# A two-layer transformer kernel: logits in four products, the first transfers in halves, no dummy products, and a new order on every engine

## The chip, the cores and the metric

The kernel runs on the 8 cores of one Trainium2 chip, four cores to a die. Every core works on two of the sixteen batches, with all weights of its own, and no core talks to another. The metric is the device time of one execution in microseconds, set by the slowest core.

Engines are named as in the profile: PE multiplies matrices (PEld is its weight load), DVE, ACT and POOL work element by element, SP issues transfers. ACT can issue transfers too. Each engine runs its own list of instructions in order and waits on semaphores.

## The reference

A batch is 256 tokens of 128 values. With `LN` for the normalisation of a token:

```python
x = x + attn_a(LN(x))              # 16 heads of 64, causal
x = x + ffn(LN(x))
n = LN(x); x = n_and_residual      # attn_b returns n + attention(n), not causal, with gelu, added to x
x = x + ffn(LN(x))

def ffn(x):                        # 16 experts of width 64, the best 2 of each token, and one shared expert
    shared = silu(x @ Sg) * (x @ Su) @ Sd
    probs = softmax(x @ Wr)
    cw = probs where it is among the token's two largest, else 0
    return shared + sum_e cw[:, e] * (silu(x @ Wg[e]) * (x @ Wu[e]) @ Wd[e])
```

All data are float32. The third line stands for `x + attn_b(LN(x))`, where `attn_b(n) = n + gelu(attention(n)) @ Wpost`.

## The kernel before, in words

A core runs eight stages: attention and experts of the first layer for its batches 0 and 1, then the second layer's. `u` counts attention and expert units (0 to 3), `n` pairs of heads (0 to 31), `h` heads (0 to 63), `k` blocks of experts (0 to 35, nine to a unit: the shared expert and eight pairs).

**Products.** Where float32 accuracy is wanted, operands are split into a high and a low part in a shorter format, `three` makes three products of them (`hi·hi`, `hi·lo`, `lo·hi`: lines 644 to 646). The first four pairs of heads (`PLAIN = 4`) are the exception: their queries and keys are single products of the unsplit weights `raw_w` with the unsplit input `xt_full` (line 690), which needs no low parts and can start as soon as the first weights are there.

**The beginning.** The first layer's weights come in six pieces of 128 rows by 512 columns (256 KB each): pieces 0 to 3 hold the queries and keys of two, two, two and two pairs of heads, pieces 4 and 5 the values. SP issues the upper half of the rows of batch 0's input, then pieces 4, 5, 3 and batch 1's input; ACT issues the lower half of the input, then pieces 0, 1, 2 (`load_piece`, line 414). The two queues are served by the same 16 DMA engines. Meanwhile PE runs 24 dummy products (`fill:24`, line 641), DVE and POOL normalise the input, PE turns it (`x_t:0`, line 666), ACT rounds the pieces (`a_hi`, line 541), makes `xt_full` (`x_full:0`, line 559) and takes queries and keys out of PSUM (`qk_hi`, line 573); DVE makes the low parts of the weights (`a_lo`, line 829). Then come the scores (line 713), their maxima with the causal mask (`max`, line 898, DVE), the exponentials (`exp`, line 584, ACT), reciprocals, scaling (POOL), the turning of the probabilities (`turn`, line 725, PE), `av` (line 739) and the output sums (`out`, line 752).

**Experts.** `logits` (six products: `three` for either of the two token tiles, 16 columns each), the softmax and choice of the best two on DVE (`router`), `cw_t`, which turns the choice, a round trip of it through DRAM that spreads it over the partitions (SP: `cw_kept`, `cw_wide`), and for each block `gate_up` (six products of 256 columns), `silu` (ACT), `hidden` (DVE), `weigh` (DVE or POOL, line 407), `down` (one product for either token tile, line 752). `down` of all nine blocks adds up in one PSUM bank, DVE adds that bank to `x` (`add`, line 920), and SP stores the batch (line 466).

**What sets the order.** The table `ORDER` holds for every engine the list of its steps, and for PE the PSUM banks that each step fills (`qk:1=1`: the pair 1 into bank 1). `each_step` goes through it. Waits follow from it: a step waits for its operands and for the last user of its bank to have been read.

## Time and profile before

| | |
|---|---|
| runs, us | 198.09, 194.96, 197.04; median 197.04 |
| the profiled execution: its time, us | 195.53 |
| the profiled execution: span of its slowest core (core 3), us | 193.7 |
| the eight cores' spans, us | 188.2 to 193.7 |
| PE busy on core 3, us (share of the span) | 184.3 (95%) |
| DVE, ACT, POOL busy, us | 146.7, 132.4, 90.2 |

The difference between 195.53 and 193.7, 1.83 us, lies outside the span. All times in traces count from the first instruction of a core. A product of unsplit float32 operands (lines 641, 666, 690, 713, 725, 739, 752) stands in the profile's counts as up to two rows; the lists of order count it once. The time is that of the slowest core, so a stage matters on the core that is late there. Busy shares say which engine has work; which wait ends last is read from the stage.

### The profile page before, as it was taken

How to read it: one execution, taken by the hardware profiler on the slowest of the kernel's cores; microseconds unless marked ns; L12 is line 12 of the kernel's file. 1: busy time of each engine (PE TensorE's matmuls, PEld its weight loads, DVE VectorE, ACT ScalarE, POOL GpSimd, SP SyncE). 2: the span in 40 equal slices, each digit the busy share in tenths (PEclk: the TensorE clock that was granted, in tenths of full speed). 3: DMA queues.
4: the chain of work that ended last, by engine and by line, in shares of the span. 5: the costliest groups of instructions: out<-in, count | busy, mean ns of one | idle time of the engine just before them, and what ended most of it. 6: DMA issues, size and time to landing. Idle time of an engine off the chain costs nothing.

```text
span 193.7 us, 4934 instructions; the slowest of 8 cores (188.2 to 193.7 us)
## 1 busy us (share of the span) xinstructions
PE 184.3 (95%) x1592; PEld 161.9 (84%) x1592; DVE 146.7 (76%) x512; ACT 132.4 (68%) x423; POOL 90.2 (47%) x135
## 2 busy tenths in 40 slices
PE   6389999999999999999999999999999999999994
PEld 6277789797897988899889897988699696999984
DVE  1135996779999967568889999999778998168562
ACT  3047999999997765403799786699998666633520
POOL 3010656744969563432008976752762960023041
PEclk9958999999999999999999999999999999999999
DMA  5820465733000006200052000000000000260350
GB/s 106 171 101 0 108 182 178 222 79 151 5 2 0 3 3 164 58 0 3 2 156 65 0 7 0 0 3 0 3 0 5 0 2 0 65 158 0 106 145 27
DMA packets 4039, 11.05 MB, mean 57 GB/s; under 512 B 752, under 2 KB 1328, under 8 KB 3888
## 3 DMA queue, kind: packets, MB, share of 16 engines
q1 hardware_dynamic: 3504, 9.91, 19.0%
q10 hardware_dynamic: 512, 0.85, 1.7%
q8 instruction: 13, 0.21, 0.4%
q14 instruction: 10, 0.08, 0.2%
HBM read 10.43 MB, written 0.33 MB: 56 GB/s over the span
## 4 chain that ended last, share of the span: by engine, by line
PE 69%; DMA 11%; issue 5%; POOL 5%; DVE 5%; ACT 2%; SPq 1%; ACTq 0%; POOLq 0%; DVEq 0%
PE bank L739 12%; PE bank L725 12%; PE bank L752 10%; PE bank L713 10%; PE bank L644 7%; PE bank L646 6%; PE bank L645 6%; DMA cw_wide<-cw_kept 5%; DMA raw_w<-in_attn_a 4%; PE bank L690 3%; POOL probs L504 2%; POOL raw_e L407 2%; DMA cw_kept<-cw_rows 2%; DVE raw_e L992 1%; PE bank L666 1%
## 5 line engine op out<-in xcount | busy, mean ns | idle before, releaser
L504 POOL TENSOR_TENSOR probs<-probs,rec 128x512 f32<-128x512 f32 x32 | 33.1, 1053 | 30.4 <-DVE rec L905 30.1
L509 POOL TENSOR_TENSOR probs<-probs,rec 128x128 f32<-128x128 f32 x64 | 32.9, 544 | 24.1 <-DVE rec L905 24.1
L912 DVE COPY probs_t<-bank 128x384 f32<-128x384 f32 (+1 forms) x64 | 38.1, 613 | 4.1 <-PE bank L725 4.1
L584 ACT ACTIVATE probs<-bank,negmax 128x256 f32<-128x256 f32 x64 | 29.7, 488 | 6.1 <-DVE negmax L890 5.9
L725 PE MATMUL bank<-ident,probs 128*128 128x128 f32 x224 | 31.7, 276 | 0.3 <-POOL probs L504 0.3
L584 ACT ACTIVATE probs<-probs,negmax 128x128 f32<-128x128 f32 x64 | 28.3, 449 | 1.5 <-DVE negmax L898 1.4
L725 PEld LDWEIGHTS bank<-ident,probs 128*128 128x128 f32 x224 | 24.9, 141 | 3.7 <-issue 1.9
L739 PE MATMUL bank<-probs_t,values 128*64 128x256 f32 (+1 forms) x256 | 26.4, 356 | 0.0
L739 PEld LDWEIGHTS bank<-probs_t,values 128*64 128x64 f32 x256 | 16.7, 137 | 8.1 <-issue 0.8
L890 DVE TENSOR_REDUCE negmax<-bank 128x2 f32<-128x512 f32 x32 | 21.1, 681 | 2.4 <-PE bank L713 2.3
L898 DVE CUSTOM_DVE_ANT_0 probs<-bank,masks 128x128 f32<-128x128 f32 x64 | 19.4, 349 | 4.2 <-issue 2.1
L644 PE MATMUL bank<-xt_hi,e_hi 128*128 128x256 f32 x72 | 21.4, 298 | 0.0
L407 POOL TENSOR_TENSOR raw_e<-cw_wide,raw_e 128x256 f32<-128x256 f32 x16 | 12.5, 784 | 18.8 <-DMA cw_wide<-cw_kept 12.0
L626 ACT ACTIVATE silu_s<-bank 128x256 f32<-128x256 f32 x31 | 11.0, 385 | 14.0 <-PE bank L646 8.4
L646 PE MATMUL bank<-xt_hi,e_lo 128*128 128x256 f32 x72 | 20.3, 281 | 0.0
L645 PE MATMUL bank<-xt_lo,e_hi 128*128 128x256 f32 x72 | 20.2, 281 | 0.0
L752 PE MATMUL bank<-raw_e 128*128 128x128 f32 x144 | 18.9, 279 | 0.4 <-POOL raw_e L407 0.4
L752 PEld LDWEIGHTS bank<-raw_e 128*128 128x128 f32 x144 | 17.3, 191 | 1.1 <-POOL raw_e L407 1.0
L644 PE MATMUL bank<-xt_hi,w_hi 128*128 128x256 f32 x56 | 17.2, 308 | 0.0
L992 DVE TENSOR_TENSOR raw_e<-bank,silu_s 128x256 f32<-128x256 f32 x31 | 12.4, 417 | 5.5 <-ACT silu_s L626 4.3
L752 PE MATMUL bank<-raw_o,cat 128*128 128x128 f32 x128 | 16.0, 275 | 0.0
L645 PE MATMUL bank<-xt_lo,w_hi 128*128 128x256 f32 x56 | 15.8, 281 | 0.0
(104 smaller groups left out, 427.7 us busy)
## 6 DMA issues: line engine op xcount, KB each, us to landing
cw_wide<-cw_kept SPq DMA_DIRECT2D x16, 256.0 KB, 4.6
raw_w<-in_attn_b SPq DMA_DIRECT2D x3, 512.0 KB, 4.3
raw_e<-in_experts SPq DMA_DIRECT2D x1, 1152.0 KB, 5.6
raw_w<-in_attn_a SPq DMA_DIRECT2D x3, 256.0 KB, 8.1
raw_w<-in_attn_a ACTq DMA_DIRECT2D x3, 256.0 KB, 8.5
raw_e<-in_experts SPq DMA_DIRECT2D x1, 576.0 KB, 3.7
raw_o<-in_attn_a SPq DMA_DIRECT2D x1, 512.0 KB, 4.8
raw_o<-in_attn_b SPq DMA_DIRECT2D x1, 512.0 KB, 4.7
```

The source lines that it names most:

```text
L504: last = eng.tensor_tensor(probs[:, h % PROBS, :, :], probs[:, h % PROBS, :, :], rec[:, h % PROBS, :].unsqueeze(2).to_broadcast([P, TILES, ...
L509: last = eng.tensor_tensor(part, part, rec[:, h % PROBS, t:t + 1].to_broadcast([P, (t + 1) * P]), ALU.mult)
L584: last = eng.activation(probs[:, h % PROBS, t, 0:keys], scored, ACT.Exp, scale=-1.0 if causal else 1.0, bias=negmax[:, h % PROBS, t:t + 1] ...
L644: eng.matmul(dst, a_hi, b_hi, start=True, stop=False)
L645: eng.matmul(dst, a_hi, b_lo, start=False, stop=False)
L646: return eng.matmul(dst, a_lo, b_hi, start=False, stop=True)
L725: last = eng.transpose(bank_of("turn", h)[:, turned_at(not layer, k, q)], probs[:, h % PROBS, q, k * P:(k + 1) * P], ident[:, :])
L739: last = eng.matmul(bank_of("av", n)[DH * g:DH * g + DH, q0 * P:SEQ], values[:, u % 2, k, (h % HEADS) * DH:(h % HEADS + 1) * DH], probs_t[ ...
L752: made = eng.matmul(bank_of("sum", stage)[:, t * P:(t + 1) * P], parts[:, t * P:(t + 1) * P], weights, start=first and t == 0, stop=last, ...
L890: last = eng.tensor_reduce(negmax[:, h % PROBS, :], bank[:, :].rearrange("p (t k) -> p t k", t=TILES), AX.X, ALU.max, negate=True)
L898: last = eng.tensor_tensor_reduce(probs[:, h % PROBS, t, 0:keys], bank[:, t * SEQ:t * SEQ + keys], masks[:, SEQ - keys:SEQ], -SCALE, -NEG, ...
L912: eng.tensor_copy(probs_t[:, h % TURNS, 0:cols], bank_of("turn", h)[:, 0:cols]).then_inc(turn_taken, 1)
```

## The change

Five things are changed.

1. `logits`: the high and low part of the router's weights stand side by side in one tile of 32 columns (`r_parts`). For each token tile one product of `xt_hi` with both and one of `xt_lo` with the high part: four products in place of six. The two halves of 16 columns are added by a new DVE step, `router` part 8, which writes `shifted` in SBUF; the parts after it read that instead of PSUM.
2. The first input and all six pieces are issued as halves of 64 rows, the upper half by SP, the lower by ACT, on both in the order input, 0, 1, 4, 5, 2, 3. Every piece's semaphore is waited for at 32 instead of 16.
3. `fill` is gone from PE's list.
4. In the last stage some blocks' `down` are cut by token tile (`down_a`, `down_b`, the second with a bank of its own), with an addition (`add_a`, `add_b`) and a store of 64 KB for each tile.
5. All of `ORDER` is new.

```diff
-        r_hi = sb("r_hi", [P, EXPERTS], F32R)
-        r_lo = sb("r_lo", [P, EXPERTS], F32R)
+        r_parts = sb("r_parts", [P, 2 * EXPERTS], F32R)
+        r_hi, r_lo = r_parts[:, 0:EXPERTS], r_parts[:, EXPERTS:2 * EXPERTS]
...
-        def load_piece(eng, j):
-            eng.dma_start(piece(raw_w, j), piece(attn_a, j)).then_inc(loaded_a[j], 16)
+        UPPER, LOWER = slice(0, DH), slice(DH, P)
+
+        def load_first(eng, rows):
+            eng.dma_start(x_flat[rows, 0:TILES * P], x_in[0, rows, :]).then_inc(loaded_x[0], 16)
+            for j in (0, 1, 4, 5, 2, 3):
+                cols = slice(j * 512, (j + 1) * 512)
+                eng.dma_start(raw_w[rows, cols], attn_a[rows, cols]).then_inc(loaded_a[j], 16)
...
-            eng.dma_start(x_flat[0:DH, 0:TILES * P], x_in[0, 0:DH, :]).then_inc(loaded_x[0], 16)
-            for j in (4, 5, 3):
-                load_piece(eng, j)
+            load_first(eng, UPPER)
             eng.dma_start(x_flat[:, TILES * P:2 * TILES * P], x_in[1]).then_inc(loaded_x[1], 16)
...
-            for b in range(BATCH):
-                eng.wait_ge(added, COUNT["add", STAGES - BATCH + b])
-                eng.dma_start(out[b], x_flat[:, b * TILES * P:(b + 1) * TILES * P]).then_inc(stored, 16)
-            eng.wait_ge(stored, 16 * BATCH)
+            ends = [step for step in STEPS["dve"] if step[0] in ("add", "add_a", "add_b") and step[1] >= STAGES - BATCH]
+            for name, stage in ends:
+                b, first, count = stage % BATCH, int(name == "add_b"), TILES if name == "add" else 1
+                eng.wait_ge({"add": added, "add_a": added_a, "add_b": added_b}[name], COUNT[name, stage])
+                eng.dma_start(out[b, :, first * P:(first + count) * P],
+                              x_flat[:, (b * TILES + first) * P:(b * TILES + first + count) * P]).then_inc(stored, 16)
+            eng.wait_ge(stored, 16 * len(ends))
...
-            eng.dma_start(x_flat[DH:P, 0:TILES * P], x_in[0, DH:P, :]).then_inc(loaded_x[0], 16)
-            for j in (0, 1, 2):
-                load_piece(eng, j)
+            load_first(eng, LOWER)
...
                 for t in range(TILES):
-                    tok = slice(t * P, (t + 1) * P)
-                    last = three(bank_of("logits", u)[:, t * EXPERTS:(t + 1) * EXPERTS], xt_hi[:, stage % 2, tok],
-                                 xt_lo[:, stage % 2, tok], r_hi[:, :], r_lo[:, :])
+                    tok, at = slice(t * P, (t + 1) * P), 2 * t * EXPERTS
+                    eng.matmul(bank_of("logits", u)[:, at:at + 2 * EXPERTS], xt_hi[:, stage % 2, tok], r_parts[:, :],
+                               start=True, stop=False, skip_group_check=True)
+                    last = eng.matmul(bank_of("logits", u)[:, at:at + EXPERTS], xt_lo[:, stage % 2, tok], r_hi,
+                                      start=False, stop=True, skip_group_check=True)
...
+            def down_a(k):
+                hidden_ready(k)
+                add_to_sum(("down_a", k), hid[:, k % HID, :], raw_e[:, 2, k % FBLOCKS, :], [0]).then_inc(down_a_made, 1)
+
+            def down_b(k):
+                hidden_ready(k)
+                add_to_sum(("down_b", k), hid[:, k % HID, :], raw_e[:, 2, k % FBLOCKS, :], [1]).then_inc(down_b_made, 1)
...
+            def add_a(stage):
+                eng.wait_ge(down_a_made, COUNT[SUMS["sum", stage][-1]])
...
+                dst = batch_tiles(stage)[:, 0, :]
+                eng.tensor_tensor(dst, dst, bank_of("sum", stage)[:, 0:P], ALU.add).then_inc(added_a, 1)
...
+                if part == 8:
+                    eng.wait_ge(logits_made, COUNT["logits", u])
+                    eng.tensor_reduce(shifted, lg, AX.X, ALU.add).then_inc(logits_summed, 1)
...
-        fill:24 x_t:0=0 qk:1=1 qk:0=2 qk:3=3 qk:2=4 scores:0=5,6 scores:1=7,0 scores:2=1,2 scores:3=4,5 v:1=3 qk:4=6
+        x_t:0=0 qk:0=1 qk:2=2 qk:1=3 scores:0=4,5 scores:2=6,7 scores:1=0,1 qk:3=2 v:3=3 x_t:1=4 qk:4=5 qk:5=0 qk:7=7
```

**The first products on PE.** `bank0`, `bank1` and so on are PSUM banks, `loaded_a0` and `loaded_a1` the semaphores of pieces 0 and 1. Before:

```order
L641 MATMUL bank7<-ident 128x128 x23
L666 MATMUL bank0<-ident,xn 128x128 [waits norm_done]
L690 MATMUL bank1<-silu_s,raw_w 128x256 [waits loaded_a0,x_full_done]
L690 MATMUL bank2<-silu_s,raw_w 128x256 [waits loaded_a0,x_full_done]
L690 MATMUL bank3<-silu_s,raw_w 128x256 [waits loaded_a1,x_full_done]
L690 MATMUL bank4<-silu_s,raw_w 128x256 [waits loaded_a1,x_full_done]
```

After (the scores, line 738, take the queries and keys of pair 0 out of `cw_wide`):

```order
L691 MATMUL bank0<-ident,xn 128x128 [waits norm_done,consts]
L715 MATMUL bank1<-silu_s,raw_w 128x256 [waits loaded_a0,x_full_done]
L715 MATMUL bank2<-silu_s,raw_w 128x256 [waits loaded_a1,x_full_done]
L715 MATMUL bank3<-silu_s,raw_w 128x256 [waits loaded_a0,x_full_done]
L738 MATMUL bank4<-cw_wide 128x128 [waits qk_hi_done]
```

The dummy products are gone, and the scores of the first pair stand behind three pairs of queries and keys instead of four.

**The same place on ACT.** `w_hi0` is the rounded first layer's weights, `silu_s` holds `xt_full`, `cw_wide` the queries and keys. Before:

```order
L414 DMA raw_w<-in_attn_a 128x512 x3
L537 ACT_TABLE_LOAD
L541 ACTIVATE w_hi0<-raw_w 128x512 [waits loaded_a0]
L559 ACTIVATE silu_s<-bank0 128x256 [waits turned_x]
L541 ACTIVATE w_hi0<-raw_w 128x512 [waits loaded_a4]
L573 ACTIVATE cw_wide<-bank1 128x512 [waits qk_made]
L541 ACTIVATE w_hi0<-raw_w 128x512 [waits loaded_a5]
```

After:

```order
L438 DMA raw_w<-in_attn_a 64x512 x6
L561 ACT_TABLE_LOAD
L565 ACTIVATE w_hi<-raw_w 128x512 [waits loaded_a0]
L583 ACTIVATE silu_s<-bank 128x256 [waits turned_x]
L565 ACTIVATE w_hi<-raw_w 128x512 [waits loaded_a4]
L565 ACTIVATE w_hi<-raw_w 128x512 [waits loaded_a5]
L565 ACTIVATE w_hi<-raw_w 128x512 [waits loaded_a1]
L597 ACTIVATE cw_wide<-bank 128x512 [waits qk_made]
```

The first queries and keys are taken behind the rounding of pieces 4, 5 and 1, before it behind that of piece 4 alone.

**The last products on PE**, `raw_e` holding the hidden values and the down weights. Before:

```order
L646 MATMUL bank0<-xt_hi,e_lo 128x256
L752 MATMUL bank5<-raw_e 128x128 x16
```

After:

```order
L671 MATMUL bank1<-xt_hi,e_lo 128x256
L778 MATMUL bank3<-raw_e 128x128 x2
L778 MATMUL bank7<-raw_e 128x128
L778 MATMUL bank0<-raw_e 128x128 x2
...
L778 MATMUL bank0<-raw_e 128x128 x3
L778 MATMUL bank7<-raw_e 128x128 x2
```

Tile a adds up in bank 0 and tile b in bank 7; the last two products belong to tile b.

## Rows read from the trace of the kernel before

**Rows 1.** The cores, two of eight: span and mean clock.

```profile
core 0: 188.6 us, clock 1.000
...
core 3: 193.7 us, clock 0.981
```

**Rows 2.** Stretches of core 3: length, busy of each engine, clock, DMA share, GB/s.

```profile
20.46:60.00 39.54, 39.48 (x351) 33.92 (x351) 34.29 (x168) 38.61 (x138) 26.87 (x53) 1.00 0.38 114
60.00:120.00 60.00, 59.19 (x542) 52.89 (x539) 51.40 (x167) 38.37 (x126) 30.03 (x39) 1.00 0.15 37
```

**Rows 3.** Timeline of PE on core 3: start, length, line, idle before.

```profile
1.53 4.74 PE L641 MATMUL bank<-ident 128*128 128x128 f32 x24 [1.53 <-POOL minus_half L480]
...
10.28 6.38 PE L690 MATMUL bank<-silu_s,raw_w 128*128 128x256 f32 x16 [3.79 <-ACT silu_s L559]
16.60 2.89 PE L713 MATMUL bank<-cw_wide 64*128 64x128 f32 x32
...
22.34 0.28 PE L644 MATMUL bank<-xt_hi,w_hi 128*128 128x256 f32 x1
```

**Rows 4.** The same on core 0.

```profile
7.58 3.72 PE L690 MATMUL bank<-silu_s,raw_w 128*128 128x256 f32 x16 [0.47 <-ACT silu_s L559]
```

**Rows 5.** Short stretches of core 3; the clock follows the five busy times.

```profile
15.00:15.50 0.50, 0.50 (x2) 0.39 (x2) 0.25 (x1) 0.50 (x2) 0.00 (x0) 0.50 0.00 0
16.00:16.50 0.50, 0.50 (x4) 0.24 (x2) 0.00 (x0) 0.00 (x0) 0.00 (x0) 1.00 0.00 0
```

**Rows 6.** Short stretches of core 6.

```profile
9.00:9.50 0.50, 0.02 (x1) 0.02 (x1) 0.00 (x0) 0.50 (x3) 0.00 (x0) 1.00 0.80 274
12.50:13.00 0.50, 0.50 (x3) 0.38 (x2) 0.00 (x0) 0.00 (x0) 0.00 (x0) 0.50 0.00 0
13.00:13.50 0.50, 0.50 (x4) 0.45 (x3) 0.00 (x0) 0.30 (x1) 0.00 (x0) 0.97 0.00 0
```

**Rows 7.** Timeline of ACT and DVE on core 3.

```profile
9.33 0.63 ACT L541 ACTIVATE w_hi<-raw_w 128x512 fp32r<-128x512 f32 x1 [4.78 <-DMA raw_w<-in_attn_a]
...
12.39 0.60 ACT L573 ACTIVATE cw_wide<-bank 128x512 f32<-128x512 f32 x1 [1.37 <-PE bank L690]
...
15.25 0.69 DVE L829 TENSOR_TENSOR w_lo<-raw_w,w_hi 128x512 fp32r<-128x512 f32 x1 [3.09 <-ACT w_hi L541]
...
17.57 0.29 DVE L898 CUSTOM_DVE_ANT_0 probs<-bank,masks 128x128 f32<-128x128 f32 x1 [1.63 <-PE bank L713]
...
17.79 0.42 DVE L898 CUSTOM_DVE_ANT_0 probs<-bank,masks 128x256 f32<-128x256 f32 x1
```

**Rows 8.** ACT's transfers on core 3: the input's half, issued at 0.74 us, to landing.

```profile
x<-in_x ACTq DMA_DIRECT2D x1, 64.0 KB, 2.5
```

**Rows 9.** ACT's pieces 0, 1, 2 on core 3, issued 1.35 to 2.6 us, to landing.

```profile
raw_w<-in_attn_a ACTq DMA_DIRECT2D x1, 256.0 KB, 8.0
...
raw_w<-in_attn_a ACTq DMA_DIRECT2D x1, 256.0 KB, 8.5
...
raw_w<-in_attn_a ACTq DMA_DIRECT2D x1, 256.0 KB, 9.4
```

**Rows 10.** Timeline of PE on core 3: the first two of the logits' products.

```profile
62.79 0.25 PE L644 MATMUL bank<-r_hi,xt_hi 128*128 128x16 f32 x1
62.89 0.26 PE L645 MATMUL bank<-r_lo,xt_hi 128*128 128x16 f32 x1
```

**Rows 11.** Groups by shape, core 3: a DVE reduction in the router.

```profile
L932 DVE TENSOR_REDUCE top<-bank 128x2 f32<-128x32 f32 x4 | 0.7, 180 | 0.2
```

**Rows 12.** The end of core 3: last products, last addition, last store to landing.

```profile
186.93 4.18 PE L752 MATMUL bank<-raw_e 128*128 128x128 f32 x32 [0.25 <-POOL raw_e L407]
...
191.14 0.42 DVE L920 TENSOR_TENSOR x<-x,bank 128x256 f32<-128x256 f32 x1 [1.39 <-PE bank L752]
...
out_x<-x SPq DMA_DIRECT2D x1, 128.0 KB, 1.8
```

**Rows 13.** SP's last transfer of the beginning on core 3: its issue.

```profile
2.88 2.62 SPq L428 DMA_DIRECT2D x<-in_x  x1
```

More of the change, by code:

```diff
@@ L158, with sum_of @@
         COUNT[name, i] = counted[kind]
+def sum_of(name, i):
+    if name == "out":
+        return "sum", attention_stage(i // PAIRS)
+    return "sum_b" if name == "down_b" else "sum", expert_stage(i // FBLOCKS)
+ADDING = ("out", "down", "down_a", "down_b")
 BANK, BEFORE, last_user = {}, {}, {}
@@ L914, in add @@
             def add(stage):
-                last = SUMS[stage][-1]
+                last = SUMS["sum", stage][-1]
                 eng.wait_ge(out_made if last[0] == "out" else down_made, COUNT[last])
```

240 lines of the change are left out of this document (130 added, 110 removed).

## The prediction

> **What bounds the kernel now.** I read the cores first, then the stretches, then the beginning, then the end.
>
> The cores do not agree: core 0 needs 188.6 us and core 3 193.7, at a mean clock of 1.000 and 0.981 [rows 1]. The slowest sets the time, so the 5.1 us between them are what a change can reach without speeding up any stage. From 20 us on PE is busy nearly all the time (39.48 of 39.54 us, then 59.19 of 60), with ACT at 38.61 of 39.54 beside it until 60 us [rows 2]. There is no wait to remove there: every product costs its time, and up to 60 us an ACT step does too.
>
> The 5.1 us arise before 20 us. PE begins the first queries and keys at 10.28 us on core 3 after an idle 3.79 us, and at 7.58 on core 0 [rows 3, 4]: 2.7 us. The eight products take 6.38 us there and 3.72 here: another 2.7 us, because core 3's clock is at half (0.50, the 1.2 GHz level) until after 15 us and at full (2.4 GHz) by 16 [rows 5]. Behind that the two cores do the same work, and the 5.4 us reach the end as 5.1.
>
> What PE waited for is a transfer. ACT got piece 0 at 9.33 us, rounded it, then made the input that the products read [rows 7]. In ACT's queue on core 3 the input's half (64 KB) was complete at 0.74 + 2.5 = 3.2 us, and the three pieces at about 9.3, 10.6 and 12.0 [rows 8, 9]: that is, 64, 320, 576 and 832 KB into the queue.
>
> **The change part by part.** The sum is made for core 3 and against the profiled execution's 195.53 us.
>
> *Dummy products.* They run from 1.53 to 6.3 us on core 3 [rows 3], while PE has nothing else to do. They cost the path nothing, and on core 3 they bought nothing: the clock is at half when it counts [rows 5]. On core 0 they did buy a full clock [rows 4]: without them its four pairs would take up to 6.4 us instead of 3.7. The Trainium skill ("TensorE: Matmul & The Clock Gate", "Why this matters for your kernels") advises warming the engine with products first. The rows agree for core 0 and disagree for core 3, and by that rule only the fast cores get slower. Core 0 plus 2.7 us is 191.3 and, with the savings below, 190.2; core 3 stays the slowest, so the term is 0 for the time.
>
> *Transfers in halves.* Now both queues carry a half of everything in the order 0, 1, 4, 5, 2, 3. Piece 0 lies 192 KB into the queue, piece 1 320, piece 4 448, piece 5 576, piece 2 704, piece 3 832. Read between the points above, they land on core 3 at about 6.3, 9.3, 9.9, 10.6, 11.3 and 12.0 us. Piece 0 gains 3 us. ACT issues three transfers more, ahead of its table load: the three of before were issued 0.6 us apart [rows 9], so three more take some 1.9 us, and if the last is held up as SP's last was on core 3 (2.62 us) [rows 13] 2 more. That ends before piece 5 is there in any case but the worst.
>
> *The order on ACT* gives most of this back. The rounding of pieces 4, 5 and 1 now stands ahead of the first taking of queries and keys, so that can't begin before piece 5 at 10.6. Each rounding takes 0.63 us and each taking 0.60 [rows 7]: piece 5 is rounded by 11.5 (a copy of the input lies between), piece 1 by 12.1, and the first pair is taken at 12.7. Before, that happened at 12.39 to 12.99 [rows 7]. So the landing that counts is piece 5's, not piece 0's.
>
> *The order on PE* makes the gain. Scores now need three pairs of queries and keys ahead of them rather than four. A pair costs 3.72/4 = 0.93 us at full clock, 6.38/4 = 1.6 at half [rows 3, 4]; a pair's scores cost 2.89/4 = 0.72 [rows 3]. PE starts at 7.3 (piece 0, its rounding, the input), and three pairs at half take it to 12.1, so it waits 0.6 us at most for ACT's 12.7. The scores begin at 12.7 instead of 16.60. The first maximum on DVE has the low part of piece 2, batch 1's statistics and the low part of piece 5 ahead of it (0.69 us each for the low parts, from 13.3 on): about 15.6, against 17.57 [rows 7]. For DVE and ACT this is 2.0 us earlier.
>
> For PE it is less. Its next steps go into banks that DVE's maxima must free, and the pair 7 needs the low part of piece 3, which DVE makes behind the maximum of head 5. Up to the maximum that frees the bank of that second step of values DVE has five at 0.29 + 0.42 = 0.7 us and two low parts at 0.69, in all 4.9 us, and the normalisation besides: some 21 us. A step of values, or a split pair, takes 0.71 us (four of them between the scores' end at 19.49 and 22.34) [rows 3]. The second step of values then ends at 21.7, and PE has done four pairs, three scores and five such steps: 3.72 + 2.16 + 3.55 = 9.4 us of full-clock work. Before, it had done as much (3.72 + 2.88 + 2.85) by 22.34. That is a gain of 0.6 us. The start's term lies between 0.6 (PE sets the end) and 2.0 (ACT and DVE set it until 60 us) [rows 2]; I take 1.3, since both are full in that stretch.
>
> *The clock in the beginning.* On core 3 it rose 5.4 us after PE began, on core 6 3.5 us after 9.48 [rows 3, 5, 6]. From 7.3 this gives 10.8 to 12.7, before the scores. The term above assumes that. If it rises only at 15.6, the scores take twice 0.72 and PE loses another 0.7.
>
> *Logits.* Eight of 24 products go. Starts are 0.11 us apart at 16 columns [rows 10]; with 32 columns a product can't cost less than that, and by the 256-column products' pace not more. 8 × 0.11 = 0.9 us of PE, on the path since PE is full there. The four new DVE reductions cost 0.18 us each [rows 11], hidden as long as PE has other blocks to work on; without that cover 0.7 us.
>
> *The end.* The last addition takes 0.42 us over 256 columns, the last store 1.8 [rows 12]. With 128 columns the addition takes between 0.29 (a DVE step over 128 columns) [rows 7] and 0.42; 64 KB land in no less than a few tenths below 1.8 and, by the input's half, in up to 2.5. Between a loss of 0.5 and a gain of 0.5 I take a gain of 0.2: the other tile's addition and store lie beside the last two products.
>
> *The rest of the order* has one answer: the same steps in another sequence, with PE full before. It can't gain much; it could lose where a wait opens. I take 0, with 1 us either way.
>
> Sum: 1.3 + 0.9 + 0.2 = 2.4 us, 195.53 - 2.4 = 193.1. The profiled execution is a low one: with the three runs, the middle of the four times is 196.3, 0.75 above it. So 193.9 us.
>
> **The rivals.**
> *The softmax engines set the first 60 us.* Then the 2.0 us count in full, the end gives 0.4, and the cores come closer together, since piece 5 splits them less than piece 0 with its clock did; the 0.75 goes. 195.53 - 2.0 - 0.9 - 0.4 = 192.2. For it: ACT's 38.61 of 39.54 [rows 2]. Against: PE is as full.
> *The halves gain nothing.* They do not land earlier; the start stays as it is, 195.53 - 1.1 + 0.75 = 195.2. For it: both queues share engines, and piece 0 in before landed at 9.3 although it was first in its queue [rows 9]. Against: 512 KB of two pieces were under way ahead of that point, now 256. The Trainium skill ("DMA: Bandwidth & Descriptors", "Rules for kernel authors") says of two transfers to disjoint halves of the partitions that they serialize and that one is as good; by that rule this rival holds. No row shows such halves for a piece.
> *The clock stays at half.* The waits of PE for banks between 16 and 21 us keep it at 1.2 GHz, as the wait before 10.28 did on core 3. Work at half until 26 us would cost (26 - 15.6 - 2 of waits)/2 = 4.2 us, and the time is 193.9 + 4.2 = 198.1, slower than before. It turns slower from the point where full clock comes after about 22 us. For it: no dummy products, and gaps. Against: PE works nearly without a gap from 7.3 to 15.
>
> **How the numbers follow.** Forecast (192.6 to 195.2) 0.45; softmax engines 0.25; halves gain nothing 0.2; clock 0.1. The range 191.3 to 197.0 leaves out most of the last and the low edge of the second. A measurement of this kernel can tell about 2% from no change, that is 193.1 and 201.0 around 197.04: faster by more 0.31 (the second case and the forecast's low edge), slower by more 0.02, else 0.67.
>
> **What would show it.** The first scores at 12 to 13 us and the first maximum near 15.6 on the slowest core; piece 0 near 6.3 and piece 5 near 10.6; the cores within 3 us of each other, none below 188.5; clock 0.5 until 11 to 13 us on all cores; 16 logits' products of 0.11 us; the last store about 2 us behind the last product. Wrong would be: pieces landing later than their place in the queue says, PE idle for more than 2 us between 13 and 22 us, or new waits on PE behind 60 us.

## The result and the profile after

Twenty runs of the changed kernel have a median of 197.34 us (195.19 to 217.26), twenty of the kernel before 197.59 (193.68 to 217.78). The ratio of after to before is 1.0096, with a 95% interval of 1.0058 to 1.0134. In some runs of most kernels whole pairs of cores are granted a clock of 0.81; ratios leave these out and every run more than 1.5% above its kernel's fastest (of the kernel before 7 of the 20 remain, of the changed kernel 18), medians and ranges leave out nothing, and the three kernels below with halves and all 24 dummy products had no run without such a pair. So the changed kernel is about 1% slower than the low runs of the kernel before, and by the medians of all runs as fast; the gain that was forecast, to 193.9 us, is in neither.

The profiled execution took 196.84 us. The cores, and two stretches of its slowest, core 0:

```profile
core 0: 195.0 us, clock 1.000
core 1: 193.9 us, clock 0.999
...
core 5: 192.7 us, clock 0.999
```

```profile
60.00:120.00 60.00, 57.29 (x524) 51.41 (x522) 53.17 (x163) 38.17 (x125) 29.33 (x39) 1.00 0.15 37
...
120.00:185.00 65.00, 63.11 (x567) 55.55 (x568) 49.80 (x143) 47.32 (x138) 27.28 (x29) 1.00 0.10 22
```

For the last stretch the kernel before has, on core 3:

```profile
120.00:185.00 65.00, 64.64 (x582) 56.96 (x581) 49.96 (x143) 45.28 (x137) 27.36 (x29) 1.00 0.11 29
```

The 5.1 us between the cores [rows 1] are gone: all lie within 2.3 us. But they met near the slow ones. PE, idle for 0.81 us between 60 and 120 us before [rows 2], is idle for 2.71 there now, and for 1.89 instead of 0.36 until 185. That is no matter of one core: over all eight the two stretches together have 4.44 us of idle PE on average (3.95 to 5.33), before 1.26 (1.05 to 1.59).

The beginning, PE, ACT and DVE of core 0 (start, length, idle before), against [rows 3, 7]:

```profile
5.90 0.66 PE L691 MATMUL bank<-ident,xn 128*128 128x128 f32 x2 [5.90 <-DVE xn L909]
7.86 5.06 PE L715 MATMUL bank<-silu_s,raw_w 128*128 128x256 f32 x12 [1.30 <-ACT silu_s L583]
13.38 2.59 PE L738 MATMUL bank<-cw_wide 64*128 64x128 f32 x24 [0.46 <-ACT cw_wide L597]
```

```profile
1.35 4.14 ACTq L438 DMA_DIRECT2D raw_w<-in_attn_a  x6
5.52 1.28 ACT L561 ACT_TABLE_LOAD   x1 [5.52 <-issue]
...
6.92 0.61 ACT L565 ACTIVATE w_hi<-raw_w 128x512 fp32r<-128x512 f32 x1
...
12.75 0.58 ACT L597 ACTIVATE cw_wide<-bank 128x512 f32<-128x512 f32 x1
```

```profile
15.81 0.28 DVE L938 CUSTOM_DVE_ANT_0 probs<-bank,masks 128x128 f32<-128x128 f32 x1
```

Scores begin at 13.38 us instead of 16.60, the first maximum at 15.81 instead of 17.57. The first twelve products take 5.06 us, 0.42 each, which is the half clock (0.40 there, 0.23 at full clock) [rows 3, 4]; from 12.3 us on their starts are 0.25 us apart and no longer 0.43. The profile's clock column says nothing of this rise: on this core it shows 1.00 before 12 us as well as after.

Piece 0 is complete at 6.21 us, but ACT rounds it at 6.92, because until then it issues its transfers and loads its table. This is so on all eight cores: piece 0 is complete at 5.0 to 7.6 us, the rounding begins at 6.7 to 7.8, and PE at 7.6 to 8.75. So ACT's own queue sets PE's start here, and no longer the piece.

What PE waits for on this core over the whole run, and how long the spread choices of experts take to land on it (first before, then after):

```profile
PE bank L691 <- DVE xn L909: 7.9, 4, 5.9
PE bank L715 <- ACT silu_s L583: 1.3, 1, 1.3
PE bank L812 <- DVE prob_r L1034: 0.8, 1, 0.8
PE bank L778 <- ACT cat L624: 0.7, 1, 0.7
PE bank L778 <- POOL raw_e L425: 0.5, 1, 0.5
```

```profile
cw_wide<-cw_kept SPq DMA_DIRECT2D x16, 256.0 KB, 4.5
...
cw_wide<-cw_kept SPq DMA_DIRECT2D x16, 256.0 KB, 5.4
```

The first line of the waits is 5.9 us at the very beginning and 2.0 in three later waits for turned inputs; before had 0.3 there. The waits for `prob_r` (the choice to be turned) and `cat` did not exist. The store of the choices ahead of the spreading took 2.2 us instead of 1.4 in unit 1 on this core, and 2.4 to 2.8 on cores 2, 4 and 7. The end, against [rows 12]:

```profile
188.21 4.49 PE L778 MATMUL bank<-raw_e 128*128 128x128 f32 x36 [0.50 <-POOL raw_e L425]
...
192.73 0.29 DVE L975 TENSOR_TENSOR x<-x,bank 128x128 f32<-128x128 f32 x1 [0.16 <-PE bank L778]
```

From PE's end to the end of the span it is 2.30 us (195.0 - 192.70), before 2.59 (193.7 - 191.11).

### The profile page after: what moved, and what is told of

It is laid out like the page before. It is cut to its first block, busy times and chain, and to the rows that moved or that the text cites. A ratio compares the mean times of both kernels' runs of the same rounds, so it can differ in the third digit from the quotient of the medians.

```text
span 195.0 us, 4893 instructions; the slowest of 8 cores (192.7 to 195.0 us)
## 1 busy us (share of the span) xinstructions
PE 179.7 (92%) x1560; PEld 156.2 (80%) x1560; DVE 149.9 (77%) x516; ACT 135.1 (69%) x425; POOL 89.5 (46%) x135
## 4 chain that ended last, share of the span: by engine, by line
PE 60%; issue 12%; DVE 11%; ACT 7%; DMA 4%; POOL 4%; ACTq 1%; DVEq 0%; POOLq 0%
PE bank L750 11%; PE bank L778 10%; PE bank L764 10%; PE bank L738 8%; PE bank L669 6%; PE bank L671 6%; PE bank L670 6%; DMA raw_w<-in_attn_a 4%; ACT probs L608 2%; DVE xn L909 2%; DVE negmax L930 1%; POOL root L518 1%; POOL raw_e L425 1%; DVE probs L938 1%; ACTq L438 1%
## 5 line engine op out<-in xcount | busy, mean ns | idle before, releaser
L535 POOL TENSOR_TENSOR probs<-probs,rec 128x128 f32<-128x128 f32 x64 | 32.0, 532 | 19.0 <-DVE rec L945 18.9
L650 ACT ACTIVATE silu_s<-bank 128x256 f32<-128x256 f32 x32 | 11.5, 382 | 19.8 <-PE bank L671 11.5
L669 PE MATMUL bank<-xt_hi,e_hi 128*128 128x256 f32 x72 | 21.9, 304 | 0.0
L518 POOL TENSOR_TENSOR root<-var,minus_half 128x2 f32<-128x2 f32 x8 | 6.4, 805 | 33.1 <-DVE var L900 33.0
L778 PE MATMUL bank<-raw_o,cat 128*128 128x128 f32 x128 | 16.9, 277 | 0.9 <-ACT cat L624 0.7
L1049 DVE TENSOR_TENSOR raw_e<-bank,silu_s 128x256 f32<-128x256 f32 x32 | 13.2, 419 | 5.5 <-ACT silu_s L650 3.4
```

The costliest lines, as they stand in the source:

```text
L535: last = eng.tensor_tensor(part, part, rec[:, h % PROBS, t:t + 1].to_broadcast([P, (t + 1) * P]), ALU.mult)
L669: eng.matmul(dst, a_hi, b_hi, start=True, stop=False)
L778: made = eng.matmul(bank_of(*where)[:, t * P:(t + 1) * P], parts[:, t * P:(t + 1) * P], weights, start=first and t == tiles[0], stop=last, ...
```

## The experiments

Theories: **1**, the new order opens waits behind 60 us; **2**, the beginning loses; **3**, cores in step: the two cores of a pair (0 and 1, 2 and 3, and so on) now spread their choices at the same time and get them later; **4**, the added router step lengthens the way from the logits to the choice; **5**, the fall of the clock to 0.81 goes by pairs. Results in one table (median, range and number of all runs; ratio to the kernel before, measured beside each, with its 95% interval). The kernels ran in five groups on five chips, so across groups the ratios compare better than the times.

| run | us | ratio |
|---|---|---|
| a1_old_order | 196.95 (196.42 to 198.22, 12) | 1.0087 (1.0039 to 1.0136) |
| a2_fill | 212.67 (211.33 to 214.62, 7) | 1.0854 (1.0633 to 1.1074) |
| b1_halves | 214.72 (212.03 to 216.72, 8) | 1.0923 (1.0740 to 1.1107) |
| c1_best | 211.70 (211.27 to 213.57, 7) | 1.0846 (1.0734 to 1.0959) |
| b2_logits | 206.28 (198.90 to 212.55, 8) | 1.0207 (1.0032 to 1.0382) |
| b3_no_fill | 199.07 (196.03 to 217.58, 12) | 1.0089 (1.0017 to 1.0162) |
| d1_half_wide | 194.42 (194.13 to 212.38, 12) | 0.9919 (0.9872 to 0.9966) |
| d2_half_wide | 194.89 (194.01 to 196.63, 12) | 0.9993 (0.9941 to 1.0045) |
| e1_splice | 198.76 (197.74 to 217.99, 12) | 1.0118 (1.0064 to 1.0172) |
| g1_bridge | 213.49 (197.07 to 216.26, 13) | 1.0090 (1.0017 to 1.0164) |
| g2_late_fill | 213.18 (199.78 to 215.11, 6) | 1.0170 (0.9989 to 1.0351) |
| h1_whole | 199.86 (196.35 to 203.31, 12) | 1.0093 (1.0015 to 1.0170) |
| i1_before_half | 197.22 (193.95 to 212.28, 12) | 0.9981 (0.9907 to 1.0054) |
| i2_before_short | 198.07 (196.55 to 210.15, 8) | 1.0122 (1.0017 to 1.0227) |
| j1_short_wide | 195.09 (193.53 to 212.64, 13) | 0.9973 (0.9928 to 1.0018) |
| j2_short_wide | 194.04 (193.40 to 195.24, 12) | 0.9945 (0.9901 to 0.9988) |
| k1_six | 193.35 (192.40 to 194.34, 6) | 0.9846 (0.9772 to 0.9920) |
| k2_tail | 193.82 (193.16 to 195.43, 6) | 0.9879 (0.9807 to 0.9952) |

### The old order under the changed kernel: a1_old_order

```diff
-        x_t:0=0 qk:0=1 qk:2=2 qk:1=3 scores:0=4,5
+        x_t:0=0 qk:1=1 qk:0=2 qk:3=3 qk:2=4 scores:0=5,6
```

and so on for every engine.

> The changed kernel with the old sequence of steps on every engine (the new router step put in front of the others of its unit, the last sums uncut, no dummy products); the halves and the four products of the logits stay. Theory 1, the new order: the waits of PE that the changed kernel has on core 5 behind 60 us (1.49 us before the turned input of stage 3, 0.85 before stage 5's, 0.75, 0.77 and 0.89 among the last experts and outputs) come from the new sequence. Then these waits shrink to those of before, all cores come to 189.5 to 191.5 us and the time to 191.5 to 193.5, a ratio of 0.97 to 0.98. Theory 2, the beginning: without dummy products and with halves every core is as late as the slow ones were; then this kernel, which begins just so, stays at 196 to 198, a ratio of 0.995 to 1.01.

The ratio is the one that theory 2 gave. Theory 1 falls as the explanation of the time: another order, the same time. PE's waits on its slowest core (0, 194.8 us) are others:

```profile
PE bank L781 <- POOL raw_e L428: 3.8, 4, 1.4
...
PE bank L815 <- DVE prob_r L1037: 0.6, 2, 0.4
```

That order waited 0.4 us for weighed blocks in the kernel before (core 3):

```profile
PE bank L752 <- POOL raw_e L407: 0.4, 2, 0.2
```

Its blocks are weighed when the spread choices land, and these land after 5.4 us here. Something of theory 1 is left: from 60 to 185 us PE is idle for 3.44 us on average over the eight cores, 1.0 less than in the changed kernel, but on the core that sets the time for as long (4.54 and 4.60).

### Dummy products and halves together: a2_fill, b1_halves, c1_best

The first is the changed kernel with

```diff
-        x_t:0=0 qk:0=1 qk:2=2 qk:1=3
+        fill:24.7 x_t:0=0 qk:0=1 qk:2=2 qk:1=3
```

the second the kernel before with the halves of the change,

```diff
-            for j in (4, 5, 3):
-                load_piece(eng, j)
+            load_first(eng, UPPER)
...
-            for j in (0, 1, 2):
-                load_piece(eng, j)
+            load_first(eng, LOWER)
```

the third a1_old_order with its dummy products back:

```diff
-        x_t:0=0 qk:1=1 qk:0=2 qk:3=3
+        fill:24.7 x_t:0=0 qk:1=1 qk:0=2 qk:3=3
```

> The changed kernel with the 24 dummy products put back in front of everything on PE. Theory 1, the new order: the waits behind 60 us stay, PE's first queries and keys take 3 instead of 5 us, but ACT's taking of them is bound by the rounding of pieces 4, 5 and 1, so the gain is 0 to 1 us, a ratio to the kernel before of 1.00 to 1.01. Theory 2, the beginning: the missing dummy products are what the fast cores lost; then it gains 2.5 to 4 us, 193 to 195, a ratio of 0.98 to 0.99.

> The kernel before with one part of the change, the transfers in halves in the order input, 0, 1, 4, 5, 2, 3; order and dummy products as before. Theory 1: piece 0 is complete by 5 to 7.6 us on all cores, PE goes from the dummy products to the first queries and keys with a wait under 1.5 us and at full clock, so every core is as the fast ones of before were (188.4): spans of 188 to 190, time 190 to 192, a ratio of 0.965 to 0.975. Rival, the halves gain nothing: piece 0 lands as late on some cores as before, their clock falls back to half there, spans up to 193.5, a ratio of 0.995 to 1.00.

> The old order and its dummy products, with the halves and the four products of the logits; the last sums uncut. Theory 1: the gain of the halves (5 us on the slow cores) and of 8 products of 0.11 us add up: spans of 187.5 to 189, time 189 to 191, a ratio of 0.955 to 0.97, and faster than the same without dummy products by 0.5 to 2.5 us. Rival: the added router step lies on the way of the choice of experts and takes the logits' 0.9 us back, ratio as with halves alone.

No theory foresaw what came: medians of 212 to 215 us. Cores of b1_halves, and core 0 and core 3 of it (the clock is the third number from the end):

```profile
core 0: 210.0 us, clock 0.858
core 1: 209.8 us, clock 0.856
core 2: 190.5 us, clock 1.000
core 3: 192.1 us, clock 0.991
```

```profile
11.00:11.50 0.50, 0.50 (x5) 0.17 (x3) 0.47 (x1) 0.23 (x1) 0.00 (x0) 1.00 0.28 76
12.50:13.00 0.50, 0.50 (x8) 0.46 (x8) 0.49 (x3) 0.50 (x2) 0.20 (x1) 0.81 0.00 0
20.00:160.00 140.00, 139.87 (x1116) 123.50 (x1115) 106.43 (x355) 98.58 (x322) 67.93 (x98) 0.81 0.18 44
175.00:190.00 15.00, 14.05 (x124) 12.22 (x121) 7.38 (x31) 7.40 (x18) 1.41 (x2) 1.00 0.34 72
```

```profile
11.00:11.50 0.50, 0.50 (x2) 0.35 (x2) 0.00 (x0) 0.24 (x1) 0.00 (x0) 0.50 1.07 393
...
20.00:160.00 140.00, 138.40 (x1262) 120.53 (x1262) 120.89 (x411) 109.58 (x363) 79.29 (x113) 1.00 0.16 46
```

Core 0 was at full clock (2.4 GHz) by 7.5 us, fell to 0.81 at 12 and came back at 171. Core 3 was back at half clock at 11 us; it and its partner kept full clock afterwards. In c1_best the pair of cores 0 and 1 escaped likewise (192.6 and 195.8 us, the other six 208 to 210), core 1 having been at half clock; in a2_fill the pair 4 and 5 (191.9 and 189.9), which had reached full clock last of all, at 7.3 and 7.5 us. That time is not what decides: in c1_best the cores 3 and 5 reached it at 7.4 and 7.5 us and fell with their partners. In every one of the 22 runs of the three kernels one pair at least was at 0.81, mostly three or four, and but for one case both cores of a pair or neither. Between a1_old_order and c1_best only the dummy products differ: no run of 12 with such a pair, then 7 of 7. Between the kernel before and b1_halves only the halves do: 6 of 17, then 8 of 8. So the dummy products, of no use to core 3 of before, are harmful once the pieces come early; where they were not punished, they did help (189.9 us on core 5 of a2_fill against 192.7 after). Over all runs on record a pair was at 0.81 in 38 of 135 of the kernel before and in 6 of 129 of the eleven kernels without dummy products, the changed one among them.

The Trainium skill ("TensorE: Matmul & The Clock Gate", "Seeing it yourself") has a limiter that takes a whole die to 13/16 of the clock once a third core of it runs dense products. The level agrees (0.81); the rule doesn't: here pairs fell, with the other pair of the die at 1.00 beside them, and the changed kernel runs all eight cores at full clock from 11 to 14 us on, in 19 of 20 runs without it.

### Single parts in the kernel before: b2_logits, b3_no_fill

b2_logits takes over the four products and the new step, in every unit, with order, transfers and dummy products of before:

```diff
-        router:0.0 router:0.1
+        router:0.8 router:0.0 router:0.1
```

b3_no_fill is the kernel before with

```diff
-        fill:24 x_t:0=0 qk:1=1 qk:0=2
+        x_t:0=0 qk:1=1 qk:0=2
```

> The kernel before with one part of the change, the logits in four products and the router step that adds their halves; whole transfers, dummy products and order as before. Theory 3, cores in step: in before one core of each pair (0 and 1, 2 and 3, 4 and 5, 6 and 7) runs 3 to 5 us behind the other; that stays so here, so the spread choices of experts land as in before (4.5 us in the middle of 16) and the logits' products save their 0.9 us: spans 187.5 to 193, a ratio of 0.99 to 1.00. Theory 4, the added router step: it lengthens the way from the logits to the weighed blocks by 0.2 to 0.4 us per unit, PE waits for weighed blocks 1 to 4 us as in the kernel with the old order and halves (3.8 us on core 0): spans up to 194.5, a ratio of 1.00 to 1.01.

> The kernel before without its 24 dummy products, nothing else. Every core should begin at half clock (0.50): the cores that were at 188.4 lose up to 2.7 us, the others stay. Theory 3, cores in step: the two cores of a pair come within 3 us of each other, their spread choices land later (over 5 us in the middle), the slowest core gets 0.5 to 1.5 us longer, a ratio of 1.00 to 1.01. Rival, no contention: the slow cores stay at 193 to 193.7 and the ratio is 1.00, landings stay at 4.5 us.

Without dummy products the kernel before is as slow as the changed one, so theory 2 holds for this part. Core 3, early in this execution, needs 191.1 us, where early cores of before needed 188.2 to 188.9, and late cores stand at 193.5 to 196.7; on core 1 PE starts late, mostly at half clock, and waits for weighed blocks besides (1.8 us). Its spread choices land after 4.7 to 4.9 us on the eight cores, between theory 3's "over 5" and the rival's 4.5, so this run doesn't decide theory 3. Why piece 0 came 2 us later there than on the late cores of before, no run shows:

```profile
12.24 5.82 PE L690 MATMUL bank<-silu_s,raw_w 128*128 128x256 f32 x16 [5.52 <-ACT silu_s L559]
```

```profile
PE bank L752 <- POOL raw_e L407: 1.8, 2, 1.1
```

b2_logits is inconclusive: in its profile the store of the choices took 2.2 to 3.3 us in the second layer instead of 1.4 on all cores, for which no run shows a reason. Such stores, over 1.6 us, are also 5 to 9 of 32 in the five profiled kernels without dummy products that have the new order in the first layer (after, d2_half_wide, e1_splice, h1_whole, j1_short_wide), and none in the six with the old one (a1_old_order, b3_no_fill, d1_half_wide, j2_short_wide, k1_six, k2_tail). They may be a part of what the new order costs; no run separates them.

### Half the bytes: d1_half_wide, d2_half_wide, i1_before_half

```diff
-                        row = cw_kept[u, g, part * 4 * SEQ:(part + 1) * 4 * SEQ]
+                        row = cw_kept[u, g, part * 4 * SEQ:(part * 4 + 2) * SEQ]
...
-            return eng.tensor_tensor(place, cw_wide[:, u % 2, block, :], place, ALU.mult)
+            return eng.tensor_tensor(place, cw_wide[:, u % 2, block // 4 * 4 + block % 2, :], place, ALU.mult)
```

> The kernel with the old order, halves, four logits' products and no dummy products (ratio 1.009 before), which spreads only two of each four experts' weights over the partitions and weighs all blocks with those: half the bytes of the spreading (128 in place of 256 KB a transfer) are left out, so the blocks of experts get wrong weights; no instruction of PE, ACT, DVE or POOL is left out. Theory 3, cores in step: landings fall from 5.4 us to under 4.5, PE's waits for weighed blocks from 3.8 us on core 0 to under 1, spans 189 to 191.5, a ratio of 0.975 to 0.99. Theory 4, the router step, or theory 1, the order: the waits stay above 2 us on core 0 and the ratio is 1.00 to 1.01.

> The changed kernel, spreading only two of each four experts' weights in the same way (half the bytes left out, wrong weights of blocks, no engine's instruction left out). Theory 3, cores in step: what of its waits hangs on the landings goes (0.89 us among the last blocks, part of the 1.49 before the turned input of stage 3): 1 to 2.5 us, a ratio of 0.997 to 1.004. Theory 1, the new order: its waits stay as they are (1.49, 0.85, 0.77, 0.75), the ratio stays at 1.005 to 1.013.

> The kernel before, spreading only two of each four experts' weights (half the bytes of the spreading left out, so the blocks of experts get wrong weights; no engine's instruction left out). Theory 3, cores in step: in before the landings are early enough (8.6 us from the store's issue to the last landing, against 9.4 in the changed kernel) and PE waits for weighed blocks only 0.4 us; half the bytes give under 1 us, a ratio of 0.995 to 1.00. Rival: the spreading costs every order the same; then it gains 2 to 2.5 us as in the two kernels with cores in step, a ratio of 0.985 to 0.99.

By the ratios half the bytes give 1.7% under the old order, 1.0% in the changed kernel, and 0.2% (not to be told from none) in the kernel before, whose spreading got shorter by more (7.1 to 5.2 us from the first issue to the last landing, 7.5 to 6.8 under the old order). The first lies between the ranges of theory 3 and of its rivals (landings 4.6 us, PE's waits 1.5 on core 7), the other two in theory 3's. The time of the kernel before scatters with its late pieces (by the medians half the bytes gain 0.7% there), so PE's idle time from 60 to 185 us, which the start doesn't enter, says more: on average over eight cores it falls from 3.44 to 2.83 us under the old order, from 4.44 to 3.84 in the changed kernel, and from 1.26 to 1.14 in the kernel before. So what the bytes cost depends on the kernel, as theory 3 has it. Core 1 of i1_before_half (193.1 us):

```profile
cw_wide<-cw_kept SPq DMA_DIRECT2D x16, 128.0 KB, 3.0
```

```profile
60.00:120.00 60.00, 59.52 (x548) 53.40 (x545) 52.15 (x169) 38.85 (x127) 30.36 (x40) 1.00 0.07 20
120.00:180.00 60.00, 59.55 (x538) 51.89 (x537) 47.07 (x135) 42.87 (x130) 27.37 (x29) 1.00 0.03 10
```

PE is as full as with whole bytes [rows 2]. That the landings depend on the distance in time shows when issues and landings of the eight profiled kernels with 256 KB transfers and no core at 0.81 are put together, 128 cases (four pairs, four units each), each the mean over both cores of the time from the first issue to the last landing: 7.97 us where the two cores of a pair begin within 0.5 us of each other (19 cases), 7.59, 7.36, 7.25 and 7.11 up to 1, 2, 3 and 4 us, 7.08 beyond (22). Every core's time counts from its own first instruction, so this takes the cores of a pair to start together. It holds within one kernel too: in the changed one 8.00 us in unit 0, with the pairs 0.2 us apart, and 7.38 in unit 2, with 1.4. The pairs of before were 4.7 us apart on average, those of the changed kernel 0.8.

### After's first layer with before's second: e1_splice

Up to the first scores of the second layer the changed table, from there that of a1_old_order; on PE:

```diff
-        gate_up:17=1 qk:18=2 scores:17=0,5 scores:16=3,6 qk:19=7
+        gate_up:17=1 qk:18=2 v:11=7 scores:16=1,3 scores:18=0,4 qk:19=2
```

> The changed kernel up to the first scores of the second layer, from there on the old sequence of steps on every engine, the last sums uncut. Theory 1, the new order's own waits: those of the changed kernel before the turned input of stage 5 (0.85 us), at the last turned choices (0.77) and at the first gelu (0.75) go, while the beginning stays as early: 1 to 2 us less than the changed kernel, a ratio to the kernel before of 0.997 to 1.004. Theory 3 alone, cores in step: what the old order saves, its waits for weighed blocks give back on the slowest core, as in the kernel with the old order throughout: a ratio of 1.005 to 1.012.

Theory 3's figure: no gain; on its slowest core PE waits 2.1 us for weighed blocks, and PE's idle time from 60 to 185 us is that of the changed kernel (4.37 us on average).

### Clock earlier by fewer dummy products: g1_bridge, g2_late_fill

Both are e1_splice; g1_bridge with

```diff
-        x_t:0=0 qk:0=1 qk:2=2
+        x_t:0=0 fill:7.7 qk:0=1 qk:2=2
```

and g2_late_fill with

```diff
-        x_t:0=0 qk:0=1 qk:2=2
+        fill:12.7 x_t:0=0 fill:7.7 qk:0=1 qk:2=2
...
+                eng.wait_ge(loaded_x[0], 2 * 16)
```

> The same with 7 dummy products between the turned input (5.9 us) and the first queries and keys (7.6 us), where PE has nothing to do. If the clock rises by what PE does before, full clock comes 1 to 1.5 us earlier (near 11 instead of 12.4 us), the spans shrink by 0.5 to 1 us and the ratio by 0.003 to 0.005. No core falls to 0.81, since none is at full clock by 7.5 us. Rival: the first values are bound by ACT's roundings and nothing moves.

> The same with 12 more dummy products ahead of the turned input, begun when the input has landed (3.4 us) and not at once as with the 24 (1.5 us). Full clock should come between 6.8 and 10.2 us. Theory 5, pairs: a pair falls to 0.81 for some 160 us at 12 us when both its cores are at full clock by 7.3 us (three pairs in each of the three kernels with halves and 24 dummy products; the pairs that escaped had a core at half clock after 8 us, or rose at 7.3 and 7.5). Then most pairs escape here: spans of 190 to 192.5 where they do, a ratio of 0.985 to 0.997 if all do. Rival: dummy products and halves together bring the fall whenever they end; then most spans are 207 to 210 and the time 209 to 213.

Both missed. Seven dummy products brought the fall to 0.81 in 8 of 13 runs, though none were expected to; without it the ratio is 1.0090 against 1.0118, which the intervals can't tell from no change. With nineteen some pair fell in 4 of 6. Full clock on both cores by 7.3 us, as theory 5 had it, is not the condition: in g2_late_fill the cores 0 and 1 reached it at about 9 us and fell at 13.6, and in c1_best a pair fell of which one core reached it at 7.5. That it goes by pairs holds in both.

### Whole transfers in the changed kernel: h1_whole

```diff
-            for j in (0, 1, 4, 5, 2, 3):
+            for j in (4, 5, 3) if rows == UPPER else (0, 1, 2):
                 cols = slice(j * 512, (j + 1) * 512)
-                eng.dma_start(raw_w[rows, cols], attn_a[rows, cols]).then_inc(loaded_a[j], 16)
+                eng.dma_start(raw_w[:, cols], attn_a[:, cols]).then_inc(loaded_a[j], 16)
```

> The changed kernel with whole transfers, pieces 4, 5, 3 issued by SP and 0, 1, 2 by ACT as before; all else as changed. If the halves bring piece 0 earlier (5.0 to 7.6 us against 7 to 9.3), undoing them costs the late core of each pair 1.5 to 3 us: spans up to 196 to 198, a ratio of 1.015 to 1.03, and the two cores of a pair 2 to 5 us apart again. Rival, the halves gain nothing: the same spans as the changed kernel, a ratio of 1.005 to 1.013.

The ratio is the rival's. The median is 1.1 us above that of e1_splice, which begins in halves and ran beside it (199.86 and 198.76), so the time leaves the question open. The starts do not: PE begins at 7.21 us on core 0 and at 12.45 on core 2 (196.7 us), on all eight cores between these, with halves in the changed kernel between 7.60 and 8.75; piece 0 is complete at 6.1 to 11.5 us, with halves at 5.0 to 7.6. The halves, or the sequence of pieces that came with them, take away the late starts. The Trainium skill ("DMA: Bandwidth & Descriptors", "Rules for kernel authors") advises one transfer in place of two to disjoint halves of the partitions. These starts (7.60 to 8.75 against 7.21 to 12.45 us) speak against that for the late cores here. A likely reason is that the late half of piece 0 no longer stands behind a whole other piece; no run shows that by itself.

```profile
12.45 4.92 PE L715 MATMUL bank<-silu_s,raw_w 128*128 128x256 f32 x12 [5.60 <-ACT silu_s L583]
```

### Nothing left out but bytes: j1_short_wide, j2_short_wide, i2_before_short

```diff
-        cw_rows = sb("cw_rows", [EXPERTS, 2, SEQ])
-        cw_wide = sb("cw_wide", [P, 2, FPAIRS, SEQ])
+        cw_rows = sb("cw_rows", [EXPERTS, 2, SEQ], F16)
+        cw_wide = sb("cw_wide", [P, 2, FPAIRS, SEQ], F16)
+        qk_store = sb("qk_store", [P, FPAIRS, SEQ])
...
-        cw_kept = nc.dram_tensor("cw_kept", (UNITS, 2, FPAIRS * SEQ), F32, kind="Internal").ap()
+        cw_kept = nc.dram_tensor("cw_kept", (UNITS, 2, FPAIRS * SEQ), F16, kind="Internal").ap()
```

> The changed kernel with the choices of experts taken, stored and spread as two-byte floating-point numbers: 128 in place of 256 KB a transfer, nothing left out, a rounding of the choices at eleven binary digits. Theory 3: as with half of the experts' weights left out, ratio 0.995 to 1.003, if the transfers' rows of 2 KB go at the same rate. Rival: the products of two-byte by four-byte numbers are slower on DVE and POOL, or the landing is bound by the number of rows; then 1.005 to 1.015.

> The same in the kernel with the old order, halves, four logits' products and no dummy products, where half the bytes gave 0.992: 0.988 to 0.996 by theory 3, 1.005 to 1.015 by the rival.

> The kernel before with the choices in two-byte numbers, nothing left out. Theory 3: the same as with half the experts' weights left out, 0.995 to 1.00, since there is little waiting to remove; the two kernels with cores in step then come out at or below it. Rival: 0.985 to 0.99, and the kernel before stays ahead of both.

The queries and keys also get a place of their own (`qk_store`), which the kernels with half the bytes do not have. As theory 3 had it for the two kernels in step (1.2 and 1.4% less than with four-byte choices). The kernel before did not gain: PE's idle time from 60 to 185 us stays (1.24 us on average, 1.26 with four bytes). That its ratio is 1.2% up, outside both ranges, rests on four runs (spans up to 197.5 in the profiled one) and stays open.

### Logits and last sums by themselves: k1_six, k2_tail

k1_six is b1_halves with two-byte choices and

```diff
-        fill:24 x_t:0=0 qk:1=1 qk:0=2
+        x_t:0=0 qk:1=1 qk:0=2
```

k2_tail is j2_short_wide with

```diff
-        down:27=5 down:24 down:26 gate_up:34=0 down:28
+        down_a:27=5 down_b:27=4 down:24 down:26 gate_up:34=0 down_a:28 down_b:28
```

> The kernel with the old order, halves, no dummy products and choices in two-byte numbers, but with the logits in six products as before and without the added router step. If the four products save 8 times 0.11 us of PE, this one is 0.9 us slower than with them: a ratio of 0.997 to 1.001. Theory 4, the added router step eats it: the same 0.990 to 0.996.

> The kernel with the old order, halves, no dummy products, four logits' products and choices in two-byte numbers, and with the last sums and stores by token tile as in the changed kernel. The stretch from the last product to the end shrinks by 0.2 to 0.3 us: a ratio of 0.991 to 0.995; not to be told from 0.9945 by the time, but by the spans' end.

The four products save nothing: with six the kernel is, if anything, faster (193.35 us against 193.82 for k2_tail beside it), and below both of its ranges. Core 0 of j2_short_wide and core 3 of k1_six:

```profile
60.00:120.00 60.00, 58.43 (x527) 52.22 (x527) 52.76 (x160) 37.85 (x124) 27.70 (x37) 1.00 0.07 20
...
120.00:185.00 65.00, 64.17 (x577) 56.40 (x576) 50.14 (x145) 44.39 (x133) 27.42 (x31) 1.00 0.08 18
```

```profile
60.00:120.00 60.00, 59.18 (x540) 53.53 (x539) 52.07 (x164) 38.13 (x125) 28.49 (x37) 1.00 0.07 20
120.00:185.00 65.00, 64.71 (x582) 57.06 (x581) 50.02 (x143) 44.49 (x133) 27.51 (x31) 1.00 0.06 18
```

The products do run at the old pace (starts 0.11 us apart, 0.44 us a unit instead of 0.66), but PE is idle for 2.40 us in the two stretches instead of 1.11; 0.5 of it is waiting for the choice that is to be turned (`prob_r`, two times), a wait that k1_six hasn't. On average over the eight cores it is 2.18 instead of 1.33, 0.85 us more, as much as eight products save (0.88). This fits theory 4; no run has the router step without the four products. Cutting the last sums brings 0.3 us where it acts: 2.3 us from the begin of the last addition to the end in k2_tail (189.29 to 191.6), 2.6 in j2_short_wide (189.03 to 191.6).

k1_six, which keeps of the change only the halves and the missing dummy products, and adds two-byte choices, beats both kernels: 1.5% less than before (0.8 to 2.3%), and than after 2.5% less by the ratios (0.9846/1.0096), 2.0% by the medians.

## Why the prediction was wrong

**The step that failed** is that PE would stay as full behind 60 us as before: "There is no wait to remove there", and so, for the rest of the order, "with PE full before ... I take 0, with 1 us either way". PE's idle time from 60 to 185 us is 4.60 us on the slowest core after and 1.17 before, 3.43 more, and none of that was in the sum. With it the sum gives 195.53 - 2.4 + 3.43 = 196.6; 196.84 was measured. The prediction had named new waits behind 60 us as a sign of being wrong. Means over the eight cores of each profiled execution:

| kernel | distance of partners, us | spreading, first issue to last landing, us | PE idle 60 to 185, us |
|---|---|---|---|
| before | 4.7 | 7.1 | 1.26 |
| before, two-byte (i2) | 5.0 | 5.0 | 1.24 |
| before without dummy products (b3) | 2.5 | 7.3 | 2.11 |
| old order, halves, six products, two-byte (k1) | 1.0 | 5.4 | 1.33 |
| the same with four products and router step (j2) | 0.6 | 5.7 | 2.18 |
| j2 with four-byte choices (a1) | 1.5 | 7.5 | 3.44 |
| after, two-byte (j1) | 1.3 | 5.2 | 3.10 |
| after | 0.8 | 7.7 | 4.44 |

From k1 to after that is 3.1 us more, in three parts: 0.85 with the four products and their router step (j2), 0.9 with the new order and the cut last sums as well (j1), 1.3 with the four-byte choices on top. Taken the other way, the order is 1.0 (a1 to after) and the four bytes 1.3 (j2 to a1). Each kernel has one profile, so parts of 0.85 to 1.0 have no rank among them. By itself the order stayed within its "1 us either way". The rest came from a longer chain in front of a wait that was just covered, which the logits' term took as hidden, and from landings that are now waited for, which had no term. How much of the last 1.3 us is due to the cores in step is open: that makes the landing 0.6 us later, two-byte choices make it some 2 us earlier, and no run has the old order with halves, no dummy products, six products and four-byte choices.

**Start, 1.3 us.** The mechanism held in the main: scores at 13.38 us (12 to 13 foreseen), first maximum at 15.81 (15.6), clock up at 12.3 us (10.8 to 12.7), piece 0 at 6.2 (6.3). Piece 5 came at 11.7 instead of 10.6, and PE began at 7.86 instead of 7.3, held up by ACT's issuing, of which the prediction had only asked whether it ends before piece 5. The gain on core 0 is what PE's end leaves: later by 1.59 us, less 3.43, plus the 0.88 that the products save, so about 1.0 us in the first 60 us; by the same sum 3.4 on core 5. The halves have a part in that: with them scores begin at 12.1 to 13.5 us on the eight cores, without (h1_whole) at 12.0 to 17.3. The base was low as well: 196.3 us from four times, 197.6 from twenty.

**Logits, 0.9 us.** The products save 8 times 0.11 us as foreseen. The reductions were "hidden as long as PE has other blocks to work on"; they were not, as it seems: idle time took 0.85 back on average over the cores, near the 0.7 that stood there for reductions without cover.

**The end, 0.2 us:** 0.3 (2.59 to 2.30 us).

**Dummy products, 0.** "On core 3 they bought nothing" is right, but the time is that of the slowest of eight cores in each run, not of core 3: removing them alone costs 0.9% (b3_no_fill). I took the early cores' loss for free. They lose about 3 us (191.1 to 191.8 against 188.2 to 188.9), and the partners come from 4.7 to 2.5 us of each other; PE's idle time from 60 to 185 us rises by 0.85 us on average, and the slowest core waits 1.8 us for weighed blocks, 0.4 before.

**The rivals.** The clock did not stay half. Piece 0 in halves did land earlier on the late cores. That softmax engines set the time was not tested apart. The missing rival was that cores held apart by a late piece get their spread choices sooner.

## What to carry to other kernels

A chain that ends just in time is on the path as soon as anything is put into it: price added steps and transfers by the slack of their consumer, not by the engine's cover. On several cores a change that brings them into step also brings their transfers together; look at the landing times of the late core and its partner before counting the spread between cores as gain. And a part of a change may only be there to make another safe, as leaving out the dummy products keeps the halves from the fall to 0.81 here: try parts alone and together.

## What the runs showed of the hardware that was not expected

- Pairs of cores fall to 0.81 of the clock at 12 us and stay there until 171 us (b1_halves, a2_fill, c1_best), 15 to 20 us of time; the partner falls with it, the other pair of the die need not. What exactly brings it stays open: with few dummy products it came in some runs only (g1_bridge 8 of 13, g2_late_fill 4 of 6).
- The spreading of 1 MB from DRAM takes 7.1 us from the first issue to the last landing when the partner is over 4 us away, 8.0 when it does the same within 0.5 us (taking both to start together).
- Six transfers issued by ACT take 4.14 us of its queue's time on core 0 of the changed kernel, 3.9 to 5.0 on all cores; the table load (1.28 us) and the first rounding stand behind them.
